# Adjacency times dropped-out x, plus residual and layernorm: one 64-partition accumulator over fifteen 512-row sections, then four single row blocks

## The edit

The row blocks are divided anew: fifteen sections of four row blocks (512 rows) in one loop body, and four single row blocks in a second loop. In a section each column block has one matmul of 512 columns into `acc[0:D]`; partitions 64 to 127 of the bank are not written by it. `aggT` has 64 partitions, and it is turned back in four matmuls with 64 x 64 of `ident`. The ring is one section (16.8 MB) and SyncE refills a third of it when TensorE has used that third. GpSimd waits for the loads and counts landed blocks up in one semaphore, on which TensorE waits at every four column blocks. Single row blocks still alternate between the halves; they lie in the first half of the ring, two at a time, so that the third loads when the first has been used, and the fourth when the second has. The large store follows the fifteenth section, and the last row block has a store of its own.

```diff
-HALF = 3 * P
-CB = 2 * HALF // P
-TB = 16
-SLOTS = 3
-LOOPED = 9
-WIDE_LOADS = [12, 12, 12, 8, 8, 4, 4, 4]
-SINGLE_LOADS = [[24, 24, 16], [18, 14, 10, 8, 6, 4, 2, 2]]
+WIDTH = 512
+CB = WIDTH // P
+SECTIONS = 15
+GROUP = 4
+GROUPS = ROWS // GROUP
+LOADS = [24, 20, 20]
+LAST_LOADS = [24, 16, 12, 12]
+SINGLES = 4
+SINGLE = ROWS * P
+PIECES = [18, 14, 10, 8, 6, 4, 2, 2]
+SINGLE_LOADS = [[32, 32], [32, 32], [24, 24, 16], [18, 14, 10, 8, 6, 4, 2, 2]]
...
-        adj_ring = sb("adj_ring", [P, SLOTS * SLOT])
+        adj_ring = sb("adj_ring", [P, ROWS * WIDTH])
-        aggT = sb("aggT", [P, WIDE])
+        aggT = sb("aggT", [D, WIDTH])
...
+            with sp.Fori(1, SECTIONS - 1) as g:
+                for k, first in enumerate(starts(LOADS)):
+                    sp.wait_ge(groups_used, (g - 1) * GROUPS + (first + LOADS[k]) // GROUP)
+                    piece = slice(first * WIDTH, (first + LOADS[k]) * WIDTH)
+                    sp.dma_start(adj_ring[:, piece],
+                                 load_of(adj_sections[g], LOADS, k, WIDTH)).then_inc(adj_loaded[k], 16)
...
+            for i in range(SINGLES):
+                if i < 2:
+                    sp.wait_ge(groups_used, (SECTIONS - 1) * GROUPS + (i + 1) * SINGLE // (GROUP * WIDTH))
+                else:
+                    sp.wait_ge(acc1_ready, i - 1)
...
+            with pool.Fori(0, SECTIONS - 1) as g:
+                for k in range(len(LOADS)):
+                    pool.wait_ge(adj_loaded[k], (g + 1) * 16)
+                    pool.sem_inc(groups_landed, LOADS[k] // GROUP)
...
-            with pe.Fori(0, LOOPED // TOGETHER) as r:
-                for k in range(TOGETHER):
-                    g = r * TOGETHER + k
-                    for t in range(TILES):
-                        n = k * TILES + t
-                        pe.wait_ge(adj_loaded[n % SLOTS], (r * (TOGETHER * TILES // SLOTS) + n // SLOTS + 1) * 16)
-                        multiply(pe, n % SLOTS * SLOT, TB, t * TB, HALF)
-                    start_z(pe, g, g * CB, HALF)
-                    turn_back(pe, g, HALF)
+            with pe.Fori(0, SECTIONS) as g:
+                for c in range(GROUPS):
+                    pe.wait_ge(groups_landed, g * GROUPS + (c + 1))
+                    for b in range(c * GROUP, (c + 1) * GROUP):
+                        last = nc.tensor.matmul(acc[0:D, :], xd[:, b, :], adj_ring[:, b * WIDTH:(b + 1) * WIDTH],
+                                                start=(b == 0), stop=(b == ROWS - 1))
+                    last.then_inc(groups_used, 1)
+                pe.wait_ge(z_begin, g + 1)
+                nc.tensor.matmul(z[:, 0:CB * D], ident[:, :], xc_flat[:, bass.ds(g * (CB * D), CB * D)],
+                                 start=True, stop=False)
+                pe.wait_ge(acc_copied, g + 1)
+                for k in range(CB):
+                    last = nc.tensor.matmul(z[:, k * D:(k + 1) * D], aggT[:, k * P:(k + 1) * P], ident[0:D, 0:D],
+                                            start=False, stop=(k == CB - 1))
+                last.then_inc(z_ready, 1)
+            with pe.Fori(0, SINGLES // 2) as r:
+                for k in range(2):
+                    first = 0
+                    for blocks in PIECES:
+                        pe.wait_ge(singles_landed, r * (2 * ROWS) + (k * ROWS + first + blocks))
+                        for b in range(first, first + blocks):
+                            h = b % 2
+                            last = nc.tensor.matmul(acc1[k][h * D:(h + 1) * D, 0:P], xd[:, b, :],
+                                                    adj_ring[:, k * SINGLE + b * P:k * SINGLE + (b + 1) * P],
+                                                    start=(b < 2), stop=(b >= ROWS - 2))
+                        first += blocks
+                    last.then_inc(acc1_ready, 1)
+                    pe.wait_ge(z1_begin, r * 2 + (k + 1))
+                    nc.tensor.matmul(z1[k][:, 0:D], ident[:, :], xc_flat[:, bass.ds((r * 2 + (SINGLE_ROW0 + k)) * D, D)],
+                                     start=True, stop=False)
+                    pe.wait_ge(acc1_copied, r * 2 + (k + 1))
+                    nc.tensor.matmul(z1[k][:, 0:D], aggT1[k][:, :], fold[:, :],
+                                     start=False, stop=True).then_inc(z1_ready, 1)
```

More of the change, by code:

```diff
@@ L10, with starts, build @@
 BANK = 512
-HALF = 3 * P
-CB = 2 * HALF // P
-TB = 16
-TILES = ROWS // TB
-SLOT = TB * 2 * HALF
-SLOTS = 3
-LOOPED = 9
[L21 to L28, removed]
-WIDE_LOADS = [12, 12, 12, 8, 8, 4, 4, 4]
-SINGLE_ROW = [WIDE_ROW0 + WIDE_CB, WIDE_ROW0 + WIDE_CB + 1]
-SINGLE_LOADS = [[24, 24, 16], [18, 14, 10, 8, 6, 4, 2, 2]]
-DIRECT = [0, 1]
-LOADS = [MAIN + len(WIDE_LOADS), MAIN + len(WIDE_LOADS) + len(SINGLE_LOADS[0])]
+WIDTH = 512
[6 more added lines that the diff above has]
+SINGLES = 4
+SINGLE_ROW0 = SECTIONS * CB
+SINGLE = ROWS * P
+PIECES = [18, 14, 10, 8, 6, 4, 2, 2]
+SINGLE_LOADS = [[32, 32], [32, 32], [24, 24, 16], [18, 14, 10, 8, 6, 4, 2, 2]]
 P_DROP = 0.1
 EPS = 1e-5
[L39 to L59, removed]
+def starts(sizes):
+    return [sum(sizes[:k]) for k in range(len(sizes))]
+def build(nc, x, adj_sections, adj_last, adj_single, u, out):
     f32 = mybir.dt.float32
@@ L88, in build @@
         xd_sum = sb("xd_sum", [P, ROWS])
-        aggT = sb("aggT", [P, WIDE])
[L90 to L99, removed]
+        aggT = sb("aggT", [D, WIDTH])
+        sq = sb("sq", [P, CB, D])
+        sq_sum = sb("sq_sum", [P, CB])
+        std = sb("std", [P, CB])
+        rstd = sb("rstd", [P, CB])
+        aggT1 = [sb(f"aggT1_{k}", [P, P]) for k in range(2)]
+        sq1 = [sb(f"sq1_{k}", [P, D]) for k in range(2)]
+        sq_sum1 = [sb(f"sq_sum1_{k}", [P, 1]) for k in range(2)]
+        std1 = [sb(f"std1_{k}", [P, 1]) for k in range(2)]
+        rstd1 = [sb(f"rstd1_{k}", [P, 1]) for k in range(2)]
         acc = bank("acc")
         z = bank("z")
-        acc1 = [bank(f"acc1_{i}") for i in range(2)]
-        z1 = [bank(f"z1_{i}") for i in range(2)]
+        acc1 = [bank(f"acc1_{k}") for k in range(2)]
+        z1 = [bank(f"z1_{k}") for k in range(2)]
         u_loaded = sem("u_loaded")
         x_loaded = sem("x_loaded")
-        adj_loaded = [sem(f"adj_loaded{i}") for i in range(SLOTS)]
-        last_loaded = [sem(f"last_loaded{i}") for i in range(len(LAST))]
-        tile_used = sem("tile_used")
+        adj_loaded = [sem(f"adj_loaded{i}") for i in range(len(LOADS))]
+        last_loaded = [sem(f"last_loaded{i}") for i in range(len(LAST_LOADS))]
+        single_loaded = [sem(f"single_loaded{i}_{k}") for i in range(SINGLES) for k in range(len(SINGLE_LOADS[i]))]
+        groups_landed = sem("groups_landed")
+        singles_landed = sem("singles_landed")
+        groups_used = sem("groups_used")
+        acc1_ready = sem("acc1_ready")
         mask_ready = sem("mask_ready")
@@ L130, in build, with load_of @@
         rstd1_ready = sem("rstd1_ready")
-        y1_ready = sem("y1_ready")
+        z1_begin = sem("z1_begin")
         out_stored = sem("out_stored")
-        wide_stored = sem("wide_stored")
         last_stored = sem("last_stored")
+        def load_of(section, sizes, k, width):
+            first = P * sum(sizes[:k]) * width
+            return section[first:first + P * sizes[k] * width].rearrange("(p c) -> p c", p=P)
         block = ctx.enter_context(nc.Block())
@@ L141, in _ @@
             sp.dma_start(xc_flat[:, :], x_rows[:, :]).then_inc(x_loaded, 16)
[L142 to L158, removed]
+            for k, first in enumerate(starts(LOADS)):
+                piece = slice(first * WIDTH, (first + LOADS[k]) * WIDTH)
+                sp.dma_start(adj_ring[:, piece], load_of(adj_sections[0], LOADS, k, WIDTH)).then_inc(adj_loaded[k], 16)
@@ new lines, in _ @@
+            with sp.Fori(1, SECTIONS - 1) as g:
+                for k, first in enumerate(starts(LOADS)):
+                    sp.wait_ge(groups_used, (g - 1) * GROUPS + (first + LOADS[k]) // GROUP)
+                    piece = slice(first * WIDTH, (first + LOADS[k]) * WIDTH)
+                    sp.dma_start(adj_ring[:, piece],
+                                 load_of(adj_sections[g], LOADS, k, WIDTH)).then_inc(adj_loaded[k], 16)
+            for k, first in enumerate(starts(LAST_LOADS)):
+                sp.wait_ge(groups_used, (SECTIONS - 2) * GROUPS + (first + LAST_LOADS[k]) // GROUP)
+                piece = slice(first * WIDTH, (first + LAST_LOADS[k]) * WIDTH)
+                sp.dma_start(adj_ring[:, piece], load_of(adj_last, LAST_LOADS, k, WIDTH)).then_inc(last_loaded[k], 16)
@@ new lines, in _ @@
+            n = 0
+            for i in range(SINGLES):
[3 more added lines that the diff above has]
+                    sp.wait_ge(acc1_ready, i - 1)
+                for k, first in enumerate(starts(SINGLE_LOADS[i])):
+                    at = i % 2 * SINGLE + first * P
+                    sp.dma_start(adj_ring[:, at:at + SINGLE_LOADS[i][k] * P],
```

(143 more changed lines are left out.)

## The program it belongs to

```python
keep = (u >= 0.1).astype(x.dtype)
x_drop = x * keep / (1.0 - 0.1)
y = x + jnp.matmul(adj, x_drop)           # adj 8192 x 8192, x 8192 x 64, float32
m = jnp.mean(y, axis=-1, keepdims=True)
v = jnp.var(y, axis=-1, keepdims=True)
out = (y - m) / jnp.sqrt(v + 1e-5)
```

## Where the time went without the edit

| | before |
|---|---|
| time, median of 3 | 647.86 us |
| profiled execution, its own time | 647.95 us |
| its span in the profile | 646.2 us |
| PE busy (matmul) | 508.4 us, 79% |
| DMA, mean over the span | 425 GB/s, 274.89 MB |
| chain that ended last | DMA 67%, PE 32% |
| granted TensorE clock, mean | 0.928 |

### One profiled run, no edit

One profiled execution on the slowest core, in us unless ns is written; L12 is line 12 of the kernel. 1 busy time (PEld: TensorE's weight loads), 2 busy tenths in 40 slices (PEclk: granted clock), 3 DMA queues, 4 the chain that ended last, 5 costly groups with the idle time before them and its releaser, 6 DMA issues.

```text
span 646.2 us, 6234 instructions
## 1 busy us (share of the span) xinstructions
PE 508.4 (79%) x2906; PEld 217.7 (34%) x2906; DVE 38.8 (6%) x42; ACT 37.7 (6%) x56; POOL 0.7 (0%) x6
## 2 busy tenths in 40 slices
PE   0286888787879787877978797778798879867997
PEld 0132333233334332333433343233333323222356
DVE  3920000000000000000000000000000000000000
ACT  0000020002002000200200020010002000100001
POOL 0000000000000000000000000000000000000000
PEclk9998988979989897989889798998898979888999
DMA  9999999999999999999999999999999999999995
GB/s 375 426 430 438 436 438 436 438 433 426 427 423 430 435 438 438 438 435 429 429 429 423 438 435 438 438 435 432 426 432 423 435 435 438 441 427 419 422 422 228
DMA packets 8794, 274.89 MB, mean 425 GB/s; under 512 B 1232, under 2 KB 1488, under 8 KB 2256
## 3 DMA queue, kind: packets, MB, share of 16 engines
q1 hardware_dynamic: 8208, 272.63, 98.0%
q10 hardware_dynamic: 576, 2.10, 0.8%
HBM read 272.63 MB, written 2.10 MB: 425 GB/s over the span
## 4 chain that ended last, share of the span: by engine, by line
DMA 67%; PE 32%; SPq 0%; issue 0%; ACT 0%; DVE 0%
DMA adj_ring<-adj_tiles 56%; PE acc L172 30%; DMA adj_ring<-adj_last 11%; PE acc L194 1%; PE z L180 1%; PE z L186 0%; SPq L148 0%; PE z L202 0%; SPq L141 0%; SPq L143 0%; SPq L140 0%; SPq L155 0%; ACT sq L270 0%; ACT std L273 0%; DVE y L313 0%
## 5 line engine op out<-in xcount | busy, mean ns | idle before, releaser
L172 PE MATMUL acc<-adj_ring,xd 128*64 128x384 f32 (+1 forms) x2560 | 476.5, 535 | 132.9 <-DMA adj_ring<-adj_tiles 121.2
L172 PEld LDWEIGHTS acc<-adj_ring,xd 128*64 128x64 f32 x2560 | 191.8, 147 | 411.4 <-issue 256.0
L299 DVE TENSOR_REDUCE sq_sum<-sq 128x6 f32<-128x384 f32 (+1 forms) x10 | 5.7, 566 | 570.3 <-ACT sq L260 570.3
L258 ACT COPY aggT<-acc 128x384 f32<-128x384 f32 (+1 forms) x10 | 4.9, 489 | 579.0 <-PE acc L172 579.0
L194 PE MATMUL acc<-adj_ring,xd 128*64 128x128 f32 x252 | 15.1, 276 | 1.7 <-DMA adj_ring<-adj_last 1.7
L194 PEld LDWEIGHTS acc<-adj_ring,xd 128*64 128x64 f32 x252 | 13.7, 137 | 3.4 <-DMA adj_ring<-adj_last 2.6
L258 ACT ACT_TABLE_LOAD x9 | 11.5, 1283 | 1.2 <-DVE eps L317 1.1
L263 ACT ACT_TABLE_LOAD x9 | 11.5, 1283 | 0.2
L180 PE MATMUL z<-xc,ident 128*128 (+1 forms) x20 | 9.3, 549 | 0.0
L186 PEld LDWEIGHTS z<-ident,aggT 128*128 128x128 f32 x62 | 7.7, 191 | 3.3 <-ACT aggT L258 3.2
L186 PE MATMUL z<-ident,aggT 128*128 128x128 f32 x62 | 8.7, 277 | 0.0
(11 more groups left out here) (20 smaller groups left out, 7.8 us busy)
## 6 DMA issues: line engine op xcount, KB each, us to landing
adj_ring<-adj_tiles SPq DMA_DIRECT2D x36, 6144.0 KB, 32.7
adj_ring<-adj_last SPq DMA_DIRECT2D x3, 6144.0 KB, 33.3
adj_ring<-adj_last SPq DMA_DIRECT2D x2, 4096.0 KB, 26.6
adj_ring<-adj_last SPq DMA_DIRECT2D x3, 2048.0 KB, 27.3
adj_ring<-adj_last SPq DMA_DIRECT2D x2, 1536.0 KB, 26.7
xd<-u SPq DMA_DIRECT2D x1, 2048.0 KB, 7.8
xc<-x SPq DMA_DIRECT2D x1, 2048.0 KB, 12.2
out<-xc ACTq DMA_DIRECT2D x1, 1728.0 KB, 23.2
```

The source lines that it names most:

```text
L172: last = nc.tensor.matmul(acc[h * D:(h + 1) * D, 0:width], xd[:, first + b, :], adj_ring[:, col:col + width], start=(first + b == 0), stop ...
L258: nc.scalar.copy(aggT[:, 0:width], acc[:, 0:width]).then_inc(acc_copied, 1)
L299: nc.vector.tensor_reduce(sq_sum[:, 0:cb], sq[:, 0:cb], AX.X, ALU.add).then_inc(sq_summed, 1)
```

## Measured

Slower: a run takes 42.3% more time than it did.

The kernel after takes 921.21 us (median of 6 runs, 920.16 to 922.56) against 647.65 us before: a ratio of 1.4225, 95% interval 1.421 to 1.424. The profiled execution has a span of 919.5 us, at a mean granted TensorE clock of 1.00 (0.928 before).

A forecast was written before the change was run, and what follows sets the result against it. Loads bound the kernel before; the change, by removing the pairing of halves, was to make it TensorE-bound. Start 28 + products 820 + exits 28 + single blocks and end 46 = 922 us, predicted as 920, range 895 to 960.

The forecast's parts named there:

- The way to no slowdown: Consecutive matmuls to one half overlap, TensorE needs half of 820 us, loads bind: about 648 us; within 0.2% given 0.01.
- loads and GpSimd's counting: In a section, loads of about 39 us hide behind 55 us of TensorE; GpSimd's counting is ahead of need.
- start: Before the first matmul, which was to start at about 28 us as in the kernel before.
- products of 15 sections: Section matmuls: 15 x 64 of two records each, 1,920 x 0.427 = 820 us, with nothing pairing.
- exits of 15 sections: From a section's last product to the next section: perhaps 1.9 us each, 28 us in fifteen.
- four single row blocks and the end: Still-pairing blocks, 512 records in 31 us, plus short exits, a load wait, last normalisation and store: 46 us.
- the wait for the third single block: Among the single row blocks near the end, a wait of some 5 us for the third block's load.
- The clock: Likelier error: less than full clock granted in a stretch, so the products stretch to 850 us or more.

## Review

### Why the prediction was right, and which terms missed

**The cause.** The prediction said that the kernel before is bound by its loads only because products written to partitions 0 to 63 and to 64 to 127 run at the same time, and that one 64-partition accumulator takes that away and makes TensorE the limit. That is what happened, and it is shown from both sides. With the alternation alone put back into the changed kernel it took 647.95 us, 1.0005 times the kernel before. With the kernel before changed only so that both halves of the rows go to partitions 0 to 63, in two banks, it took 926.18 us. In the kernel before a pair of weight loads comes every 0.32 us for 384 columns; in the changed one a single one comes every 0.43 us for 512 columns.

The Trainium skill ("TensorE: Matmul & The Clock Gate", section "Why this matters for your kernels") says that matmuls whose stationary operand has fewer than 128 columns run concurrently when each output lies on PSUM partitions that put it into a column group of its own. The traces agree: two records per 0.43 us with the alternation, one without.

The way to no slowdown that the prediction named, two consecutive matmuls to one half overlapping as those to two halves do, did not happen: consecutive records to one half start 0.43 us apart, one at a time, also when they go to two banks (0.32 us for 384 columns).

**The rest of the change.** The prediction let loads and GpSimd's counting cost nothing. In the trace after, TensorE waits 27.9 us for its first load, then 0.8 us in all the rest. The run with the alternation put back, which has the new sections, ring and counting and is bound by its loads, took the time of the kernel before. So these parts do not explain the 273 us.

**The sum, term by term.** The span of 919.5 us splits as follows, with the first and the last section end at 85.57 us and 881.44 us, fourteen sections of 56.85 us apart (rounded):

| term | predicted us | measured us | from |
|---|---|---|---|
| start | 28 | 27.9 | first product |
| products of 15 sections | 820 | 828.8 | 15 x (56.85 - 1.77) and 2.6 more in the first section |
| exits of 15 sections | 28 | 26.6 | 15 x 1.77 |
| four single row blocks and the end | 46 | 36.3 | from 883.2 to 919.5 |

Two terms were mis-sized, and they cancel by luck. The products were taken at 0.427 us a step; the records go out at 0.429 us, each section has a little more than its 128 steps, and the first six or so products of the kernel follow one another at 0.855 us. That is 9 us too little. The last term was some 10 us too long: the wait for the third single block was put at 5 us and measured 0.8 us, because most of its load (890.8 to 902.2 us) lies behind the second block's 7.2 us of products; a record was put at 0.060 us and measured 0.057 us; and the four exits and the last store were rounded up. The time lies 1.7 us above the span, which the sum left out. So a sum of 922 us (forecast as 920) against 921.2 us is closer than its terms deserve.

**The clock.** The prediction feared that less than the full granted clock would stretch the products to 850 us. Only the start went that way. About six products from 27.90 us on took twice the later step, 0.855 us, which cost 2.6 us. The profile's clock reads 1.00 there, but the spacing is that of the lower level (1.2 GHz): in the run with the alternation put back, products follow one another at the same 0.85 us after a wait of 2.75 us for a load, in a window with a granted clock of 0.50.

```profile
211.03 0.24 PEld L189 LDWEIGHTS acc<-adj_ring,xd 128*64 128x64 f32 x2 [0.61 <-issue]
211.88 0.24 PEld L189 LDWEIGHTS acc<-adj_ring,xd 128*64 128x64 f32 x2 [0.61 <-issue]
```

```profile
210.00:213.00 3.00, 3.00 (x10) 0.97 (x8) 0.00 (x0) 0.00 (x0) 0.00 (x0) 0.50 0.83 360
```

So the lower level at the start of the changed kernel is inferred from its step, and not read from its clock. After the start the step was 0.429 us and the granted clock 1.00 (2.4 GHz), with TensorE busy for 699.5 of 700 us. The kernel before, which waits 121 us for loads in its looped sections, has a mean of 0.928; with its products moved to one half the first load is the only one that it waits for, and its mean is 1.00. In these runs the lower level stands at the start and behind some of the waits for loads.

### What to carry to other kernels

For stationary operands of 64 columns, ask first which PSUM partitions consecutive products write: here two halves together gave twice the rate (two records of 512 columns per 0.43 us instead of one), and a tidier loop that writes one half gives that away. The sign in a timeline is the number of weight loads per step, x2 or x1 at the same spacing. In a kernel that is bound by loads, price such a change by the step of one record times their number, and compare that with the time of the loads, instead of reading the spare time of TensorE from its busy share.

### What the runs showed of the hardware that was not expected

The halves need not alternate at every product. With a change of half every four column blocks (eight records in a row to a half) the kernel took 646.82 us, as with strict alternation. With a change every eight blocks it took 746.92 us, every sixteen 847.11 us, and never 921.21 us. Where 16 records in a row go to a half, 12.1 steps of 0.429 us passed from one run of records to the next, and where 32 do, 28.2 steps. So about four records of a busy half seem to wait aside while TensorE starts those of the other half. If every record started only after all those ahead of it had started, only one record of a run could go together with the next run, and the three kernels would have taken about 818, 877 and 902 us (estimates from the step of 0.429 us). The measured times decide against that for these float32 products on two halves of the array.

The Trainium skill ("TensorE: Matmul & The Clock Gate", Part 3, "Packing small matmuls — row/col tiling") says that matmuls keep program order in start and end. The three times do not agree with that here.
